# DLRM tower on one core: an opening in which TensorE multiplies zeros, earlier transposes of tile 0, and a gap between one-hot tables

**Profile.** One profiled execution on the slowest core, in us unless ns is written; L12 is line 12 of the kernel. 1 busy time (PEld: TensorE's weight loads), 2 busy tenths in 40 slices (PEclk: granted clock), 3 DMA queues, 4 the chain that ended last, 5 costly groups with the idle time before them and its releaser, 6 DMA issues.

```text
span 369.4 us, 13979 instructions
## 1 busy us (share of the span) xinstructions
PE 347.3 (94%) x6164; PEld 311.8 (84%) x6164; DVE 222.1 (60%) x452; ACT 197.9 (54%) x339; POOL 265.9 (72%) x276
## 2 busy tenths in 40 slices
PE   4979999989999999999999999999999999998986
PEld 3869888978779998799988999999988998896776
DVE  5896987745463576356664675566674576434142
ACT  4565835647463565453674545563664565555521
POOL 6777777777777777777777777777777777775330
PEclk9998999999899999999999999999999999999999
DMA  7979424442432433433433333433433333332110
GB/s 188 237 177 235 134 71 140 136 90 72 111 104 74 103 83 98 111 98 76 115 100 80 102 87 94 113 98 82 115 100 96 84 85 95 74 76 51 24 23 1
DMA packets 23104, 37.29 MB, mean 101 GB/s; under 512 B 6657, under 2 KB 14725, under 8 KB 23044
## 3 DMA queue, kind: packets, MB, share of 16 engines
q0 software_dynamic: 8576, 16.89, 18.3%
q1 hardware_dynamic: 11012, 11.64, 12.5%
q10 hardware_dynamic: 3456, 7.87, 7.2%
HBM read 33.27 MB, written 0.01 MB: 90 GB/s over the span
## 4 chain that ended last, share of the span: by engine, by line
PE 87%; DVE 6%; issue 3%; ACT 2%; DMA 2%; SPq 0%; ACTq 0%; DVEq 0%
PE bank_s L534 45%; PE bank_g L582 14%; PE bank_m L601 8%; PE bank_t L564 7%; PE bank_m L644 6%; PE bank_m L590 3%; DVE onehot L821 2%; PE bank_g L551 1%; DVE lo L802 1%; DMA vecs<-products 1%; PE bank_s L644 1%; PE bank_s L601 1%; ACT vecs L669 1%; PE bank_s L590 1%; DVE w_lo L854 1%
## 5 line engine op out<-in xcount | busy, mean ns | idle before, releaser
L503 POOL DMA_INDIRECT gathered<-in_tbl,ids_all x256 | 258.2, 1008 | 79.1 <-issue 77.1
L534 PE MATMUL bank_s<-onehot,hi 125*128 125x256 f32 x656 | 177.0, 306 | 4.8 <-DVE onehot L821 2.6
L821 DVE TENSOR_SCALAR onehot<-spread,row 125x768 fp32r<-125x768 int32 (+2 forms) x262 | 135.7, 555 | 56.6 <-PE bank_s L534 51.8
L534 PE MATMUL bank_s<-onehot,lo 125*128 125x256 f32 x656 | 165.2, 286 | 0.0
L534 PEld LDWEIGHTS bank_s<-onehot,hi 125*128 125x128 f32 x656 | 126.6, 193 | 13.6 <-DVE onehot L821 5.9
L534 PEld LDWEIGHTS bank_s<-onehot,lo 125*128 125x128 f32 x656 | 127.3, 194 | 0.3
L669 ACT ACTIVATE vecs<-bank_t 128x512 f32<-128x512 f32 x64 | 77.9, 1217 | 51.3 <-PE bank_t L564 41.0
L832 DVE COPY products<-bank_g 26x416 f32<-26x416 f32 x64 | 37.7, 589 | 47.0 <-PE bank_g L582 46.3
L582 PEld LDWEIGHTS bank_g<-vecs 128*26 128x26 f32 x4096 | 45.1, 103 | 21.8 <-issue 19.6
L582 PE MATMUL bank_g<-vecs 128*26 128x26 f32 x4096 | 56.3, 191 | 5.5 <-issue 4.4
L669 ACT ACTIVATE vecs<-bank_s 128x256 f32<-128x256 f32 (+1 forms) x112 | 48.5, 602 | 12.2 <-PE bank_s L534 11.8
(11 more groups left out here) (67 smaller groups left out, 199.2 us busy)
## 6 DMA issues: line engine op xcount, KB each, us to landing
spread<-in_ids_select ACTq DMA_DIRECT2D x18, 384.0 KB
gathered<-in_tbl,ids_all POOLq DMA_INDIRECT x256
products<-in_tbl SPq DMA_DIRECT2D x8, 448.0 KB
dense<-in_dense_t SPq DMA_DIRECT2D x8, 128.0 KB, 3.5
packed<-products SPq DMA_DIRECT2D x14, 64.0 KB
products<-in_w_pairs SPq DMA_DIRECT2D x1, 768.0 KB, 6.4
spread<-in_ids_select ACTq DMA_DIRECT2D x6, 128.0 KB
packed<-products SPq DMA_DIRECT2D x42, 4.5 KB
```

Source lines behind the costliest of these rows:

```text
L503: pool.indirect_dma_start(out=gathered[:, t % 2, SLOT_OF_GROUP[g] + j, :], out_offset=None, in_=tables[f - 1][:, :], in_offset=bass.Indire ...
L534: last = nc.tensor.matmul(dst[:, at:at + COLS], part[0:SEL_P, c * D:(c + 1) * D], onehot[0:SEL_P, slot, column + j * pitch:column + j * pi ...
L821: nc.vector.tensor_scalar(onehot[0:SEL_P, slot, column:column + n * pitch].rearrange("p (k b) -> p k b", k=n)[:, :, 0:COLS], ids_of(u, SEL_P),
```

**Timings so far.**

- time, median of 3 runs: 368.87 us (368.61 to 368.92)
- the profiled execution's own time: 371.34 us
- its span in the profile: 369.4 us
- TensorE busy: 347.3 us, 94%
- GpSimd busy: 265.9 us, 72%
- VectorE busy: 222.1 us, 60%
- ScalarE busy: 197.9 us, 54%
- select matmuls (line 534), high and low: 1312, 177.0 and 165.2 us
- one-hot builds (line 821): 262 in the largest group, 135.7 us

**Computes.**

```python
e = jnp.stack([tbl_0[ids[:, 0]], ..., tbl_25[ids[:, 25]]], axis=1)     # 2048 x 26 x 128, float32
all_vecs = jnp.concatenate([dense_proj[:, None, :], e], axis=1)        # 27 vectors
interactions = jnp.einsum('bnd,bmd->bnm', all_vecs, all_vecs)
rows, cols = np.triu_indices(27, k=1)
z = jnp.concatenate([dense_proj, interactions[:, rows, cols]], axis=1)
h = jnp.concatenate([z, r_dense_proj], axis=1)                         # 607 columns
h = jnp.maximum(h @ W_top1 + b_top1, 0.0)                              # 512
h = jnp.maximum(h @ W_top2 + b_top2, 0.0)                              # 256
y = h @ W_top3
```

**Change tried.** At the top of the plan TensorE gets 10, 4 and 5 matmuls on a zeroed tile, placed before the first id spread, between the first two, and after the first lead of one-hot builds. The id spreads of the steps 2 and 3 move from the opening to after selects 2 and 5. The four transposed groups of tile 0 move from after selects 34, 38, 42 and 46 to after selects 22, 26, 30 and 36. For pairs 2 to 7 all eight chunks of step 1 (three tables wide), not only chunk 5, have their one-hot columns written and read with a pitch of 258 columns between the tables in place of 256.

```diff
-APART = {1: (5,)}
+APART = {1: (0, 1, 2, 3, 4, 5, 6, 7)}
...
-    out = [("ids", 0), ("ids", 1), ("lead", 0, HALF_CHUNKS), ("table_hi", 0, 0), ("table_lo", 0, 0),
-           ("lead", HALF_CHUNKS, THIRDS), ("table_hi", 0, 1), ("table_lo", 0, 1), ("ids", 2), ("ids", 3)]
+
+    out = [("zeros", 10), ("ids", 0), ("zeros", 4), ("ids", 1), ("lead", 0, HALF_CHUNKS), ("zeros", 5),
+           ("table_hi", 0, 0), ("table_lo", 0, 0), ("lead", HALF_CHUNKS, THIRDS), ("table_hi", 0, 1), ("table_lo", 0, 1)]
...
-    for at, u in ((18, 4), (23, 5), (34, 6), (36, 7), (44, 8), (60, 9)):
+    for at, u in ((2, 2), (5, 3), (18, 4), (23, 5), (34, 6), (36, 7), (44, 8), (60, 9)):
         early[at] = early.get(at, []) + [("ids", u)]
-    for at, step in ((34, clump(0, 0)), (38, clump(0, 1)), (42, clump(0, 2)), (46, clump(0, 3))):
+    for at, step in ((22, clump(0, 0)), (26, clump(0, 1)), (30, clump(0, 2)), (36, clump(0, 3))):
         early[at] = early.get(at, []) + step
...
+            def work_on_zeros(n):
+                pe.wait_ge(s_zeros, 1)
+                for _ in range(n):
+                    nc.tensor.matmul(bank_m[:, 0:COLS], packed_lo[:, 0, 0:P], packed_lo[:, 0, :], start=True, stop=True)
+
...
             for step in PLAN:
-                if step[0] == "ids":
+                if step[0] == "zeros":
+                    work_on_zeros(*step[1:])
+                elif step[0] == "ids":
...
         def _(dve):
+            nc.vector.memset(packed_lo[:, 0, :].bitcast(f32), 0.0).then_inc(s_zeros, 1)
             dve.wait_ge(s_iota, 2)
```

More of the change, by code:

```diff
@@ L353, in dlrm_tower @@
         s_rows2 = sem("s_rows2")
+        s_zeros = sem("s_zeros")
         s_out = sem("s_out")
```

**Forecast.** The prediction took TensorE to bound the kernel from about 110 us, and VectorE to limit gains in the first 60 us. Opening 0.3, filled waits 1.1 and clock 1.0 made 2.4 us: 366.5 us, range 364.6 to 369.2.

**Outcome.** The kernel now needs 1.8% more time.

The change made the kernel slower: 375.72 us against 368.89 us (medians of 10 runs each), a ratio of 1.0176 with a 95% interval of 1.013 to 1.0221. The profiled execution took 375.92 us, its span 374.0 us. Executions of the changed kernel spread from 373.8 to 381.3 us, and those of the kernel before from 367.1 to 372.0 us; the execution that the profile before shows took 371.34 us, some 2.5 us above its median. Times in us are medians over all executions, while ratios and their intervals leave out the slow ones (over 1.5% above the fastest of the same kernel), so a ratio is not the quotient of two of these medians.

The account below looks back on a forecast made before the run.

Parts of the forecast that it names:

- the gap, which was forecast to cost nothing: Gap between tables in step 1's builds: claimed to cost and give nothing, TensorE's matmuls having kept their pace.
- The step that failed: VectorE's one-hot builds: four including one gap took 2.58 us, four without 2.51 us, so the gap should cost nothing.
- The forecast's other ground: At the builds with gaps: VectorE has idle time there, so the gap should cost nothing; no size given.
- the whole opening 0.3 us: Opening matmuls: warming TensorE on zeros looks like 2 us, but VectorE was nearly always busy, so 0.3 us given.
- VectorE bounds the opening: First 60 us: VectorE, building one-hot columns and low halves of tables, sets what TensorE can gain.
- zeros between the id spreads delay the work: Opening: the four zeros between the two id spreads delay the second spread by about 0.4 us.
- the first term: At 24 to 32 us: two earlier transpose groups, about 0.55 us each, fall into TensorE's waits for VectorE: 1.1 us.
- The second term: At 24 to 32 us: with less idle time the clock stays up, 12 matmuls at 0.129 not 0.213: 1.0 us.
- what is gained before 110 us carries to the end: From about 110 us on TensorE has no free time, so whatever it gains before that carries to the end.
- A cap: GpSimd's gathers, one each 1.31 us until 338 us, come some 4 us before needed, capping a gain near 4 us.
- The strongest way to the other side: Opening: over 2 us idle drops the clock, next 24 matmuls cost 2.1 us more: 371.0 us; slower by over 0.2%: 0.14.

**Why the prediction was wrong.**

The forecast was 366.5 us, faster; measured were 375.72 us against 368.89.

**The main cause is the gap, which was forecast to cost nothing.** With the gap in all eight chunks and nothing else changed, the kernel took 374.94 us, a ratio of 1.0116 (1.0063 to 1.0169). With the same gaps, but with the ids laid out so that a build reads the shape that it writes, it took 368.66 us (0.9991). A one-hot build whose source is one run of 768 and whose destination is three runs of 256 took 0.99 us, against 0.60 us for one run on both sides and 0.73 to 0.75 us for three runs on both. TensorE uses up a chunk in 0.71 us, and the slow builds start 0.92 us apart. So VectorE became the slower one for eight chunks of each pair from pair 2 on, and three pairs took 128.5 us in place of 123.3.

**The step that failed** read a run of four builds with a gap in it (2.58 us) beside a run of four without (2.51 us) and found no price. The two runs were not alike. In the run without a gap (from 296.24 us) the four builds start 0.52, 0.65 and 0.71 us apart, and 0.71 us is TensorE's pace for a chunk; with waits in it the run is nearly as long as a slow one. In the run that holds the gap (from 300.68 us) the builds ahead of it start 0.52 us apart, and only the one with the gap takes 0.99 us. The price stood in the profile: the view by source line has a maximum of 993 ns beside a median of 601 in that run. The forecast's other ground was that VectorE has idle time there, and it put no number to it. In the stretch of the change VectorE had about 0.2 us to spare per chunk (0.71 less 0.52), and each of seven more builds needs 0.39 us extra.

**Zeros warm the clock: the forecast gave the whole opening 0.3 us, and it cost.** With the gap back in chunk 5 alone, the new opening stood at 1.0060 (1.0023 to 1.0098); without its zeros at 1.0011 (0.9975 to 1.0046); the zeros put alone into the kernel before gave 1.0042 (1.0003 to 1.0081). The forecast was right that VectorE bounds the opening, and that zeros between the id spreads delay the work; it was too mild. With the zeros alone the first select started 1.65 us late in the profiled execution; in the changed kernel, where two id spreads had moved behind the first selects, it was on time (7.70 us against 7.71). In one execution the zeros raised the clock before the first select, and it fell at 8.6 us, after an idle of 1.03 us and among the first selects; in the profiled execution of the changed kernel the lower level lasted until 17.6 us. The Trainium skill (TensorE: Matmul & The Clock Gate, Part 1) says that the number of matmuls run at the lower level at the start varies from run to run of one kernel; the trace agrees, as in four profiled kernels with the same work up to the 22nd select the upper level came at 12.5, 12.6, 13.3 and 14.2 us. A forecast from the clock of one execution rests on one draw. Where in the execution the opening's 0.6% is lost stays open: with the gap in chunk 5 alone and the zeros in, the profiled execution began its ninth step of selects at 54.36 us, against 54.32 us in the kernel before.

**The transposes of tile 0: one wait of two was filled, and the time did not move.** The terms were 1.1 us for filled waits and 1.0 us for a clock that stays up. With the transposes moved alone the kernel took 369.19 us (1.0009). The seventh step began 1.65 us earlier, with the clock at 1.00 where it had been 0.85. In the kernel with the gaps and equal shapes, the transposes stood where they were and the clock did not fall either. Against its execution the stretch from the third to the seventh step was 0.5 us shorter (27.88 and 28.39 us), so that the first term's 1.1 us measured about 0.5. The wait for the low half of a table was still 0.97 us. The second term came from one execution: of 29 other executions of the kernel before, 23 had a mean granted clock of 0.999 or more, against 0.991 in the profiled one, so the fall that it was to save does not happen in most. The forecast also held that what is gained before 110 us carries to the end. In the profiled execution it did not: a lead of 3.3 us at 186 us was gone at 309 us, lost in stalls within bursts of product matmuls. A cap is a rival that no run tests: the forecast put a gain's limit at 4 us by GpSimd's gathers, read from an execution 2.5 us above the median. In the profiled execution of the kernel with the moved transposes and id spreads but without new gaps and zeros (367.64 us), 53% of the chain of waits went through the gathers, so that a median execution of 368.9 us may have had little left to gain.

**The strongest way to the other side** was named as an idle of over 2 us in the opening after which the clock falls, 371.0 us. In one execution with zeros a fall came after an idle of 1.03 us. Whether such falls are what the new opening costs is not shown, and its 0.6%, about 2.2 us, is the smaller part of the loss.

**What stays open.** In three pairs 3.6 of the 5.2 us lost show as stalls without a named releaser in bursts of 64 product matmuls, and only 1.4 us as more waiting between selects. One burst per pair took over 1.3 us in all eight traced pairs of the two kernels with slow builds, and in 7 of 24 pairs of the six others, always after its 45th or 46th matmul, and mostly again after the 50th or 51st. So the stall is more frequent with slow builds, and cured builds brought the time back; how one leads to the other was not tested. GpSimd's gathers came closer together in the changed kernel (one each 1.27 us in place of 1.31 between 80 and 220 of 256), but also with the equal shapes (1.28), where the loss was gone.

**What to carry to other kernels.**

Read the price of one instruction from single durations (minimum, median, maximum), never from the length of a merged run, which also holds the waits between its members. When an operation of VectorE gets a gap on one side, look at the shape that is encoded for both sides: here a contiguous operand stood in the trace as one run of 768 although the program writes it as three of 256, and giving both operands the same three runs took a build from 0.99 us to 0.73 to 0.75. Work meant to hold the clock up also stands in the queue ahead of the real work, so weigh its length against what waits behind it.

**What the runs showed that was not expected.**

Three equal runs of 256 on both sides took 0.73 to 0.75 us, between the 0.60 us of one run and the 0.99 us of unequal shapes. The same stalls, some 1.1 us together, at the same matmuls of a burst, appear or not from pair to pair in kernels whose instructions there are alike. The clock can be granted after a few microseconds of zeros and withdrawn at 8.6 us, a microsecond after the first select had started, with an idle of 1.03 us just ahead of it.
